# Attention, router and experts in one kernel: who splits the expert weights into two parts, and in which order GpSimd works

## The chip, the cores and the metric

The kernel runs on one core of a Trainium2 chip. The metric is the device time of one execution in microseconds (us), median of a few executions; lower is better. A core has five engines, each with its own instruction stream that it works through in order: TensorE (PE; its weight loads are listed as PEld), VectorE (DVE), ScalarE (ACT), GpSimd (POOL) and SyncE (SP), which here only issues transfers. Engines wait for each other by counting semaphores: an instruction stream that meets an unfulfilled wait stops there, with everything behind it.

## The reference

Four sequences of 512 tokens with 256 features. Linear attention, a residual and a layer norm, then a mixture of experts (8 experts, two per token) with a shared expert, again with a residual and a layer norm:

```
Q = relu(x Wq + bq) * decay;  K = relu(x Wk + bk) * decay;  V = x Wv + bv
KV = K^T V per head;  out = (Q KV) / (Q sum(K) + eps)
x  = layernorm(x + out Wo + bo)
w, ids = top 2 of softmax(x w_gate), made to sum to 1
routed = sum over the two choices of w * down_e(silu(gate_e(x)) * up_e(x))
shared = down_s(silu(gate_s(x)) * up_s(x))
out = layernorm(x + routed + shared)
```

## The kernel before

Products that need more accuracy than one pass are made of two-part numbers: a tensor `v` is kept as `hi` (v rounded to the fast float format, a copy into another type) and `lo = v - hi`, and `split3` (lines 329 to 331) issues three matmuls, hi*hi, hi*lo and lo*hi. Every operand of such a product is split once, by a copy and a subtraction.

The expert weights `wffn` (shared expert and eight experts, 9216 columns on 128 partitions) are split while attention runs. They come in 18 chunks of 512 columns (`NCH`, `CHUNK`). Chunk i is loaded by SyncE into one of two buffers, `stage[:, i % 2]`; `load_chunk` (line 252) first waits until chunk i-2 is split, as it lies in the same buffer. GpSimd does both halves of the split (`split_chunk`, line 1294): a copy to `wf_hi` (line 1298) and a subtraction to `wf_lo` (line 1300). Each adds one to the semaphore `wf_split`.

Attention runs over the four sequences b, software pipelined. In iteration b TensorE makes the key-value summary of b (`k_t_v`, line 371), the keys and values of b+1 in four tiles (`proj_kv`, L346 is the last matmul of each), reads out b (`attend`, L385), makes the queries of b+1 (`proj_q`), transposes the result of b (`o_transposed`, L398), and, from b = 1, transposes the normed tokens of b-1 (`x1_transposed`, L424), then projects (`proj_o`, L411 is its first matmul). ScalarE empties the banks in the same order: `kv_out` (L695, L696) for four tiles, `x1_apply` (L720, the norm of b-1), `split_x_hi` (L686, the hi part of the inputs of b+2), `q_out` (L703), `ot_hi_out` (L710, hi part of the transposed result) and `x1f_out` (L729, L732). VectorE computes `o_out`, `ot_lo_out` (L982), the moments (L1002), the top two of the router and the slots of the tokens (`slots`, L1070). `proj_o` waits for `ot_hi_out` and `ot_lo_out`, and `x1_transposed` for `x1_apply` and both `q_out`.

GpSimd's list (lines 1326 to 1358) is written out by hand. Besides the chunks, six in each of three iterations, it holds `split_x_lo` (L1290, the lo part of the inputs, which waits for `split_x_hi`), `x1_lo` (L1306), the small norm arithmetic `x1_norm` (L222 to L225), and `scatter`: per sequence eight indirect transfers (L1319) that write each token's row into the slots of its two experts in device memory. `landed` makes a scatter wait for earlier ones. Once all four sequences are scattered, SyncE loads tiles of 128 rows that belong to one expert (L297), TensorE transposes them (`e_transposed`, L588) and the expert loop of 40 tiles runs. Before it, TensorE works off as much of the shared expert as it can (`shared_gu`, `shared_dn`).

Of the kernel before, what the change touches and what calls it, by code (L numbers as in the profile page):

```python
# [17 lines left out]
NB, SEQ, D = 4, 512, 256  # L18
# [5 lines left out]
TB = SEQ // P  # L24
# [14 lines left out]
CHUNK = 512  # L39
# [5 lines left out]
EARLY_B = 2  # L45
AHEAD = 2
RING = 4

WORDS = NT // RING + 1
WORD_TILES = RING + 2  # L50
# [15 lines left out]
def build(nc, xT, x, watt, batt, bq, wffn, wgate, consts, out):  # L66
# [5 lines left out]
    with ctx:  # L72
# [114 lines left out]
        def x1t_bank(b, m):  # L187
# [6 lines left out]
            heat_ready b_cleared ones_ready bf_ready bias_in bias_ready cst_in small_in  # L194
            watt_in0 watt_in0b watt_in1 watt_in2 kvw_split qw_split ow_split
            xt_half_in xt_in0 xt_in1 xhi_half_out xlo_half_out xhi_ready xlo_first xlo_ready
            res_in0 res_in1 res_in2 res_in3 stage_in0 stage_in1 wf_split fill_made spare_in
            kv_mm kv_out q_mm q_out kvp_mm kvm_out num_mm o_out ot_mm ot_hi_out ot_lo_out
            y_mm r_out st_out mom_out nw_out nw_last_out x1_out
            x1t_mm x1f_out x1hi_out x1lo_out lg_mm lg_out  # L200
# [30 lines left out]
        def _(sp):  # L231
# [20 lines left out]
            def load_chunk(i):  # L252
                if i >= 2:

                    sp.wait_ge(S["wf_split"], 2 * (i - 1))
                sp.dma_start(stage[:, i % 2, :], wffn[:, i * CHUNK:(i + 1) * CHUNK]).then_inc(stage_in[i % 2], 16)

            for i in range(NCH):
# [65 lines left out]
        def _(pe):  # L324
# [201 lines left out]
            for b in range(NB):  # L526
                more = b + 1 < NB
                k_t_v(b)
                if more:
                    proj_kv(b + 1, 0)  # L530
                    proj_kv(b + 1, 1)
                    attend(b, range(0, 2))
                    if b >= 2:
                        ranks(b - 2)
                    proj_kv(b + 1, 2)
                    proj_kv(b + 1, 3)
                    attend(b, range(2, TB))
                    proj_q(b + 1, [0])
                    if b == 0:
                        o_transposed(b)  # L540
                        proj_q(b + 1, [1])
                    else:
                        proj_q(b + 1, [1])
                        o_transposed(b)
                        x1_transposed(b - 1)
                    proj_o(b)
                else:
                    pe.wait_ge(S["kv_out"], T)
                    pe.wait_ge(S["wf_split"], 2 * (EX // CHUNK))
                    shared_gu(0, 0, part=0)  # L550
                    attend(b, range(0, 2))
                    shared_gu(0, 0, part=1)
                    ranks(b - 2)
                    x1_transposed(b - 1)
                    attend(b, range(2, TB))
                    pe.wait_ge(S["x1f_out"], KD * (NB - 1))
                    shared_gu(0, 1, part=0)
                    o_transposed(b)
                    shared_gu(0, 1, part=1)
                    shared_gu(0, 2, part=0)  # L560
                    proj_o(b)
                if b >= 1:
                    router(b - 1)
# [51 lines left out]
                       True, True).then_inc(S["ey_mm"], 1)  # L615

            pe.wait_ge(S["te_out"], 1)
            pe.wait_ge(S["wf_split"], 2 * NCH)
            expert0, expert1, expert2 = experts_of(0)[RING - 1:]
            e_transposed(0, 0, 1)  # L620
            e_transposed(1, 1, 1)
# [43 lines left out]
        def _(act):  # L665
# [15 lines left out]
            def split_x_hi(b):  # L681
                act.wait_ge(xt_in[b % 2], 16 * (b // 2 + 1))
                if b >= 2:
                    act.wait_ge(S["q_mm"], KD * (b - 1))
                for k in range(KD):
                    last = copy(xt_hi[:, b % 2, k, :], xt_raw[:, b % 2, k, :])  # L686
                last.then_inc(S["xhi_ready"], 1)

            def kv_out(b, t):
                act.wait_ge(S["kv_mm"], b * TB + t + 1)  # L690
# [72 lines left out]
            for b in range(NB - 1):  # L763
                for t in range(TB):
                    kv_out(b + 1, t)
                if b >= 1:
                    x1_apply(b - 1)
                if b + 2 < NB:
                    split_x_hi(b + 2)
                if b == 0:  # L770
                    q_out(b + 1, [0])
                    ot_hi_out(b)
                    q_out(b + 1, [1])
                else:
                    q_out(b + 1)
                    ot_hi_out(b)
                if b >= 1:
                    x1f_out(b - 1)

            x1_apply(NB - 2)  # L780
            act.wait_ge(S["q_mm"], KD * NB)
# [483 lines left out]
        def _(pool):  # L1265
# [25 lines left out]
                                           xt_hi[:, b % 2, k, :].bitcast(F32), ALU.subtract)  # L1291
                last.then_inc(S["xlo_ready"], 1)

            def split_chunk(i):

                pool.wait_ge(stage_in[i % 2], 16 * (i // 2 + 1))
                c = slice(i * CHUNK, (i + 1) * CHUNK)
                g.tensor_copy(wf_hi[:, c], stage[:, i % 2, :]).then_inc(S["wf_split"], 1)
                pool.wait_ge(S["wf_split"], 2 * i + 1)
                g.tensor_tensor(wf_lo[:, c], stage[:, i % 2, :], wf_hi[:, c].bitcast(F32), ALU.subtract  # L1300
                                ).then_inc(S["wf_split"], 1)

# [3 lines left out]
                    g.tensor_tensor(x1t_lo[:, b, m, :], x1_t[:, m, :], x1t_hi[:, b, m, :].bitcast(F32),  # L1306
                                    ALU.subtract).then_inc(S["x1lo_out"], 1)

            def scatter(b, part):

                if part == 0:
                    pool.wait_ge(S["slots_out"], b + 1)
                    pool.wait_ge(S["tags_out"], 2 * (b + 1))
                    pool.wait_ge(S["x1_out"], TB * (b + 1))
                half = TB // 2
                first = b * TB + part * half
                for t in range(first, first + half):
                    for j in range(TOPK):
                        pool.indirect_dma_start(out=x_scat,  # L1319
                                                out_offset=bass.IndirectOffsetOnAxis(ap=slot[:, j, t:t + 1], axis=0),  # L1320
                                                in_=x1[:, t, :], in_offset=None).then_inc(S[f"scattered{b}"], 16)

            def landed(b, part):
                pool.wait_ge(S[f"scattered{b}"], 16 * TOPK * (TB // 2) * (part + 1))

            per = -(-NCH // (NB - 1))
            split_x_lo(1)
            done = 0
            for b in range(NB - 1):
                for n in range(per):  # L1330
                    if b == 2 and n == 4:
                        scatter(0, 0)
                        x1_lo(b - 1)
                        x1_norm(2)
                    split_chunk(done)
                    done += 1
                    if b == 2 and n == 4:
                        scatter(0, 1)
                    if n == 1 and b + 2 < NB:
                        split_x_lo(b + 2)  # L1340
                    if n == 5 and b == 0:
                        x1_norm(0)
                    if n == 3 and b == 1:
                        x1_lo(b - 1)
                        x1_norm(1)
            scatter(1, 0)
            x1_lo(NB - 2)
            x1_norm(3)
            landed(1, 0)
            scatter(1, 1)  # L1350
            landed(1, 1)
            scatter(2, 0)
            landed(2, 0)
            scatter(2, 1)
            landed(2, 1)
            scatter(3, 0)
            scatter(3, 1)
            x1_lo(NB - 1)

            def send(j, u):  # L1360
# [93 lines left out]
```

## Time and profile before

Three runs: median 259.64 us, 258.71 to 259.65. The profiled execution took 261.06 us, its span (first to last instruction) 259.2 us.

| | busy us | share | instructions |
|---|---|---|---|
| PE | 225.9 | 87% | 1416 |
| DVE | 150.5 | 58% | 512 |
| ACT | 121.9 | 47% | 314 |
| POOL | 149.5 | 58% | 169 |

The span has three stages: attention with the router until about 80 us, the first part of the shared expert until 134 us, the experts from 139 to 209 us, and the rest of the shared expert with the last norm. PE is busy nearly throughout; the share of an engine is an average over stages, so what an edit is worth is read from the waits in its own stage. A line of a timeline names the start and the duration in us, the engine, the line of the code, the operation, what it writes and reads, and in brackets how long the engine stood idle before it and which event ended that.

### The profile page before, as it was taken

How to read it: one execution, taken by the hardware profiler on the slowest of the kernel's cores; microseconds unless marked ns; L12 is line 12 of the kernel's file. 1: busy time of each engine (PE TensorE's matmuls, PEld its weight loads, DVE VectorE, ACT ScalarE, POOL GpSimd, SP SyncE). 2: the span in 40 equal slices, each digit the busy share in tenths (PEclk: the TensorE clock that was granted, in tenths of full speed). 3: DMA queues.
4: the chain of work that ended last, by engine and by line, in shares of the span. 5: the costliest groups of instructions: out<-in, count | busy, mean ns of one | idle time of the engine just before them, and what ended most of it. 6: DMA issues, size and time to landing. Idle time of an engine off the chain costs nothing.

```text
span 259.2 us, 5011 instructions
## 1 busy us (share of the span) xinstructions
PE 225.9 (87%) x1416; PEld 192.6 (74%) x1416; DVE 150.5 (58%) x512; ACT 121.9 (47%) x314; POOL 149.5 (58%) x169
## 2 busy tenths in 40 slices
PE   8999899799989799999973999999999999980730
PEld 3488798697878697889952988888888877870730
DVE  2942463358466569389633566666666513748991
ACT  3353604902741623830711566666666635444450
POOL 0171676898689888556681165555566540534750
PEclk9999999999999999999997799999999999998685
DMA  6944075222231120224433255555545208532134
GB/s 167 374 147 104 0 212 196 82 81 80 85 123 43 61 83 20 84 82 161 146 106 82 82 161 160 137 150 161 151 147 161 89 0 297 192 81 81 56 115 155
DMA packets 21579, 31.72 MB, mean 122 GB/s; under 512 B 3248, under 2 KB 14257, under 8 KB 21556
## 3 DMA queue, kind: packets, MB, share of 16 engines
q1 hardware_dynamic: 17552, 22.46, 28.5%
q0 software_dynamic: 3456, 8.43, 9.4%
q10 hardware_dynamic: 548, 0.53, 0.6%
q8 instruction: 13, 0.21, 0.4%
q14 instruction: 10, 0.08, 0.1%
HBM read 19.70 MB, written 12.76 MB: 125 GB/s over the span
## 4 chain that ended last, share of the span: by engine, by line
PE 49%; POOL 18%; DVE 10%; issue 8%; DMA 8%; ACT 4%; SPq 1%; POOLq 0%; DVEq 0%; ACTq 0%
PE bank L329 13%; PE bank L330 10%; PE bank L331 10%; POOL x_slots L1319 6%; PE bank L588 4%; POOL wf_lo L1300 3%; PE bank L491 3%; DMA stage<-in_wffn 3%; DMA x_slots<-x,slot 2%; DVE x L1214 2%; PE bank L516 2%; POOL x1t_lo L1306 2%; DVE stat_end L1227 2%; DMA k_sb<-y_pairs 2%; PE bank L609 2%
## 5 line engine op out<-in xcount | busy, mean ns | idle before, releaser
L1363 POOL DMA_INDIRECT y_pairs<-x_t,dst x40 | 38.9, 973 | 36.1 <-DVE dst L1172 28.9
L329 PE MATMUL bank<-wf_hi,ot_hi 128*128 x120 | 42.0, 350 | 1.5 <-issue 0.5
L1319 POOL DMA_INDIRECT x_slots<-x,slot x32 | 32.4, 1013 | 15.2 <-issue 8.3
L330 PE MATMUL bank<-wf_lo,ot_hi 128*128 x120 | 34.5, 288 | 0.0
L331 PE MATMUL bank<-wf_hi,ot_lo 128*128 x120 | 34.4, 286 | 0.0
L329 PEld LDWEIGHTS bank<-wf_hi,ot_hi 128*128 128x128 f32 x120 | 23.2, 194 | 8.3 <-issue 7.1
L329 PE MATMUL bank<-x1t_hi,wf_hi 128*128 128x512 f32 x64 | 26.2, 410 | 2.3 <-DVE xt_raw L1032 2.0
L331 PE MATMUL bank<-x1t_hi,wf_lo 128*128 128x512 f32 x64 | 25.3, 395 | 0.0
L330 PE MATMUL bank<-x1t_lo,wf_hi 128*128 128x512 f32 x64 | 25.2, 394 | 0.0
L1300 POOL TENSOR_TENSOR wf_lo<-stage,wf_hi 128x512 fp32r<-128x512 f32 x18 | 23.1, 1285 | 1.4
L330 PEld LDWEIGHTS bank<-wf_lo,ot_hi 128*128 128x128 f32 x120 | 23.5, 196 | 0.0
L331 PEld LDWEIGHTS bank<-wf_hi,ot_lo 128*128 128x128 f32 x120 | 23.3, 194 | 0.0
L1172 DVE SCALAR_TENSOR_TENSOR dst<-o_sb,te_f 128x1 f32 (+1 forms) x40 | 8.8, 220 | 22.8 <-ACT ot_hi L810 22.8
L695 ACT ACTIVATE k_sb<-bank,cst 128x256 f32<-128x256 f32 x16 | 7.7, 479 | 30.3 <-PE bank L346 28.5
L588 PE MATMUL bank<-cst,o_sb 128*128 128x128 f32 x80 | 16.8, 294 | 5.3 <-DMA o_sb<-x_slots 5.3
L815 ACT ACTIVATE q_t<-bank 128x128 f32<-128x128 f32 x40 | 11.1, 277 | 20.9 <-PE bank L331 20.9
L1032 DVE TENSOR_TENSOR xt_raw<-bank,xt_raw 128x512 f32<-128x512 f32 x16 | 10.9, 684 | 13.3 <-ACT xt_raw L739 13.2
L810 ACT CAST ot_hi<-bank 128x256 fp32r<-128x256 f32 x40 | 15.1, 377 | 4.9 <-PE bank L588 4.5
L1174 DVE TENSOR_TENSOR ot_lo<-bank,ot_hi 128x256 fp32r<-128x256 f32 x40 | 16.7, 418 | 0.0
L329 PE MATMUL bank<-wf_hi,wa_hi 128*128 128x256 f32 x32 | 9.9, 308 | 7.5 <-DVE wa_lo L1039 7.5
L825 ACT COPY x_t<-bank 128x256 f32<-128x256 f32 x40 | 14.9, 372 | 2.7 <-PE bank L331 0.7
L329 PEld LDWEIGHTS bank<-x1t_hi,wf_hi 128*128 128x128 f32 x64 | 12.1, 189 | 5.5 <-DVE xt_raw L1032 2.2
(178 smaller groups left out, 623.6 us busy)
## 6 DMA issues: line engine op xcount, KB each, us to landing
o_sb<-x_slots SPq DMA_DIRECT2D x40, 129.0 KB, 2.1
stage<-in_wffn SPq DMA_DIRECT2D x18, 256.0 KB, 2.7
x<-in_x SPq DMA_DIRECT2D x4, 512.0 KB, 6.8
out<-x SPq DMA_DIRECT2D x8, 256.0 KB, 2.5
xt_raw<-in_xT SPq DMA_DIRECT2D x3, 512.0 KB, 6.6
x_slots<-fill SPq DMA_DIRECT2D x9, 129.0 KB, 2.9
x<-in_watt SPq DMA_DIRECT2D x4, 256.0 KB, 6.1
k_sb<-y_pairs SPq DMA_DIRECT2D x2, 512.0 KB, 4.1
```

Of the source, the lines that this page charges most:

```text
L329: mm(o, w_hi, m_hi, start=start, stop=False, **more)
L330: mm(o, w_hi, m_lo, start=False, stop=False, **more)
L331: return mm(o, w_lo, m_hi, start=False, stop=stop, **more)
L588: last = nc.tensor.transpose(o[:, k * P:(k + 1) * P], xg[:, u, k * P:(k + 1) * P], ident)
L810: copy(xe_hi[:, u % 2, :, :], bank[(4, 7)[u % 2]][:, 0:KD * P].rearrange("p (k n) -> p k n", k=KD)).then_inc(S["xe_hi_out"], 1)
L815: activation(eg[:, u % 2, :], bank[u % 2][:, 0:IM], ACT.Silu).then_inc(S["eg_out"], 1)
L825: copy(ey[:, u, :], bank[5 + u % 2][:, 0:D]).then_inc(S["ey_out"], 1)
L1032: v.tensor_tensor(hf[:, i % 2, :], bank[2 * (i % 2) + 1][:, :], sg[:, i % 2, :], ALU.mult).then_inc(S["sh_out"], 1)
L1174: v.tensor_tensor(xe_lo[:, u % 2, :, :], bank[(4, 7)[u % 2]][:, 0:KD * P].rearrange("p (k n) -> p k n", k=KD), xe_hi[:, u % 2, :, :].bitca ...
L1300: g.tensor_tensor(wf_lo[:, c], stage[:, i % 2, :], wf_hi[:, c].bitcast(F32), ALU.subtract).then_inc(S["wf_split"], 1)
L1319: pool.indirect_dma_start(out=x_scat, out_offset=bass.IndirectOffsetOnAxis(ap=slot[:, j, t:t + 1], axis=0), in_=x1[:, t, :], in_offset=Non ...
L1363: pool.indirect_dma_start(out=y_scat, out_offset=bass.IndirectOffsetOnAxis(ap=dst[:, j:j + 1], axis=0), in_=ey[:, u, :], in_offset=None, b ...
```

## The change

ScalarE makes the hi part of all 18 chunks (`chunk_hi`): eight in iteration 0, eight in iteration 1 and the last two in iteration 2, placed between its other work: one behind each `kv_out`, one behind `split_x_hi`, one behind the (first) `q_out`, one behind `ot_hi_out`, one at the end. GpSimd only subtracts (`chunk_lo`), and `wf_split` now counts once per chunk. The two buffers stay, and so does the rule that chunk i is loaded when chunk i-2 is split. On GpSimd `split_x_lo(2)` stands behind the second subtraction, `split_x_lo(3)` behind the tenth, the norms and `x1_lo` at the ends of the groups of eight, and the scatters behind all chunks; they are issued in other portions, with a wait for landing after all eight of sequences 0 and 1.

```diff
 load_chunk(i):
-                    sp.wait_ge(S["wf_split"], 2 * (i - 1))
+                    sp.wait_ge(S["wf_split"], i - 1)
 scalar:
+            def chunk_hi(b, n):
+                i = b * PER + n                      # PER = 8
+                if i >= NCH:
+                    return
+                act.wait_ge(stage_in[i % 2], 16 * (i // 2 + 1))
+                copy(wf_hi[:, i * CHUNK:(i + 1) * CHUNK], stage[:, i % 2, :]).then_inc(S["wf_hi_out"], 1)
             for b in range(NB - 1):
                 for t in range(TB):
                     kv_out(b + 1, t)
+                    chunk_hi(b, t)
                 if b >= 1:
                     x1_apply(b - 1)
                 if b + 2 < NB:
                     split_x_hi(b + 2)
+                chunk_hi(b, 4)
                 if b == 0:
                     q_out(b + 1, [0])
+                    chunk_hi(b, 5)
                     ot_hi_out(b)
                     q_out(b + 1, [1])
                 else:
                     q_out(b + 1)
+                    chunk_hi(b, 5)
                     ot_hi_out(b)
+                chunk_hi(b, 6)
                 if b >= 1:
                     x1f_out(b - 1)
+                chunk_hi(b, 7)
 gpsimd:
-            def split_chunk(i):
-                pool.wait_ge(stage_in[i % 2], 16 * (i // 2 + 1))
+            def chunk_lo(i):
+                pool.wait_ge(S["wf_hi_out"], i + 1)
                 c = slice(i * CHUNK, (i + 1) * CHUNK)
-                g.tensor_copy(wf_hi[:, c], stage[:, i % 2, :]).then_inc(S["wf_split"], 1)
-                pool.wait_ge(S["wf_split"], 2 * i + 1)
                 g.tensor_tensor(wf_lo[:, c], stage[:, i % 2, :], wf_hi[:, c].bitcast(F32), ALU.subtract
                                 ).then_inc(S["wf_split"], 1)
...
             split_x_lo(1)
-            (18 chunks, six per iteration, with the norms, x1_lo and scatter(0) among them)
+            for n in range(PER):
+                chunk_lo(n)
+                if n == 1:
+                    split_x_lo(2)
+            x1_norm(0)
+            for n in range(PER, 2 * PER):
+                chunk_lo(n)
+                if n == PER + 1:
+                    split_x_lo(3)
+            x1_lo(0)
+            x1_norm(1)
+            for n in range(2 * PER, NCH):
+                chunk_lo(n)
+            scatter(0, [0, 1])
+            x1_lo(1)
+            x1_norm(2)
+            scatter(0, [2, 3])
+            landed(0, 4)
+            scatter(1, [0, 1])
+            x1_lo(2)
+            scatter(1, [2])
+            x1_norm(3)
+            scatter(1, [3])
+            landed(1, 4)
+            scatter(2, [0, 1])
+            landed(2, 2)
+            scatter(2, [2, 3])
+            landed(2, 4)
+            scatter(3, [0, 1, 2, 3])
             x1_lo(NB - 1)
```

Here `scatter(b, ts)` issues two transfers for each tile t in `ts`, and waits for the slots, tags and normed tokens of b where `ts` begins with 0.

## Rows read from the trace of the kernel before

**Rows 1.** Waits of PE from 20 to 140 us: total, times, longest.

```profile
PE bank L588 <- DMA o_sb<-x_slots: 4.8, 1, 4.8
PE bank L424 <- ACT x L720: 1.4, 1, 1.4
```

**Rows 2.** Waits of the SyncE queue from 40 to 75 us.

```profile
SPq L256 <- POOL wf_lo L1300: 30.4, 10, 6.1
```

**Rows 3.** Groups of GpSimd instructions: busy us, mean ns, idle before and releasers.

```profile
L1319 POOL DMA_INDIRECT x_slots<-x,slot x32 | 32.4, 1013 | 15.2 <-issue 8.3 <-DMA x_slots<-x,slot 4.8 <-DVE slot L1070 2.1
L1300 POOL TENSOR_TENSOR wf_lo<-stage,wf_hi 128x512 fp32r<-128x512 f32 x18 | 23.1, 1285 | 1.4
L1298 POOL CAST wf_hi<-stage 128x512 fp32r<-128x512 f32 x18 | 11.0, 612 | 5.8 <-DMA stage<-in_wffn 5.8
```

**Rows 4.** Timeline of GpSimd, 27 to 44 us.

```profile
27.89 2.54 POOL L1290 TENSOR_TENSOR xt_lo<-xt_raw,xt_hi 128x512 fp32r<-128x512 f32 x2 [7.27 <-ACT xt_hi L686]
...
31.07 1.28 POOL L1300 TENSOR_TENSOR wf_lo<-stage,wf_hi 128x512 fp32r<-128x512 f32 x1
...
35.14 0.61 POOL L1298 CAST wf_hi<-stage 128x512 fp32r<-128x512 f32 x1 [0.85 <-DMA stage<-in_wffn]
...
43.02 0.61 POOL L1298 CAST wf_hi<-stage 128x512 fp32r<-128x512 f32 x1 [1.62 <-DMA stage<-in_wffn]
```

**Rows 5.** Timeline of ScalarE, 22 to 50 us.

```profile
22.25 0.36 ACT L696 COPY v_sb<-bank 128x256 f32<-128x256 f32 x1
...
26.67 1.15 ACT L686 CAST xt_hi<-xt_raw 128x512 fp32r<-128x512 f32 x2
...
29.22 1.08 ACT L710 CAST ot_hi<-bank 128x512 fp32r<-128x512 f32 x2 [0.18 <-PE bank L398]
...
40.27 0.36 ACT L696 COPY v_sb<-bank 128x256 f32<-128x256 f32 x1
...
44.69 2.09 ACT L720 ACTIVATE x<-x,nw 128x256 f32<-128x256 f32 x4
...
47.70 1.26 ACT L703 ACTIVATE q_t<-bank,bq_sb 128x512 f32<-128x512 f32 x2
48.85 1.07 ACT L710 CAST ot_hi<-bank 128x512 fp32r<-128x512 f32 x2
```

**Rows 6.** Timeline of TensorE: first matmuls of two projections, and of the experts.

```profile
31.23 0.36 PE L411 MATMUL bank<-b_row,one_f 128*128 128x256 f32 x1 [0.67 <-issue]
...
50.97 0.35 PE L411 MATMUL bank<-b_row,one_f 128*128 128x256 f32 x1 [0.80 <-DVE ot_lo L982]
...
139.15 0.69 PE L588 MATMUL bank<-cst,o_sb 128*128 128x128 f32 x2 [4.83 <-DMA o_sb<-x_slots]
```

**Rows 7.** Timeline of VectorE: slots of sequence 0, moments of sequence 2.

```profile
68.98 0.21 DVE L1070 CAST slot<-slot_f 128x8 uint32<-128x8 f32 x1
...
77.73 0.38 DVE L1002 BATCH_NORM_AGGREGATE mv<-stat 128x2 f32<-128x6 f32 x4
```

**Rows 8.** Timeline of GpSimd, 81 to 135 us.

```profile
81.20 0.23 POOL L222 TENSOR_SCALAR nw<-mv 128x4 f32<-128x4 f32 x1
...
82.94 0.24 POOL L225 TENSOR_TENSOR nw<-nw 128x4 f32<-128x4 f32 x1
...
109.63 0.96 POOL L1319 DMA_INDIRECT x_slots<-x,slot  x1 [2.11 <-DMA x_slots<-x,slot]
...
133.50 0.96 POOL L1319 DMA_INDIRECT x_slots<-x,slot  x1 [0.30 <-issue]
```

**Rows 9.** Stretches: length, PE, PEld, DVE, ACT, POOL busy (count), granted clock, DMA share, GB/s.

```profile
139.00:142.00 3.00, 2.00 (x7) 1.21 (x8) 1.11 (x4) 0.74 (x2) 0.00 (x0) 0.50 0.46 130
```

**Rows 10.** Timeline of TensorE after its longest stop, 241 to 249 us.

```profile
241.25 0.55 PE L329 MATMUL bank<-wf_hi,wa_hi 128*128 128x256 f32 x1 [7.55 <-DVE wa_lo L1039]
...
244.38 0.39 PE L331 MATMUL bank<-wf_hi,wa_lo 128*128 128x256 f32 x1
...
248.44 0.28 PE L331 MATMUL bank<-wf_hi,wa_lo 128*128 128x256 f32 x1
```

More of the change, by code:

```diff
@@ L47 @@
 RING = 4
+PER = 8
 WORDS = NT // RING + 1
@@ L196, in build @@
             xt_half_in xt_in0 xt_in1 xhi_half_out xlo_half_out xhi_ready xlo_first xlo_ready
-            res_in0 res_in1 res_in2 res_in3 stage_in0 stage_in1 wf_split fill_made spare_in
+            res_in0 res_in1 res_in2 res_in3 stage_in0 stage_in1 wf_hi_out wf_split fill_made spare_in
             kv_mm kv_out q_mm q_out kvp_mm kvm_out num_mm o_out ot_mm ot_hi_out ot_lo_out
@@ L548, in _ @@
                     pe.wait_ge(S["kv_out"], T)
-                    pe.wait_ge(S["wf_split"], 2 * (EX // CHUNK))
+                    pe.wait_ge(S["wf_split"], EX // CHUNK)
                     shared_gu(0, 0, part=0)
@@ L617, in _ @@
             pe.wait_ge(S["te_out"], 1)
-            pe.wait_ge(S["wf_split"], 2 * NCH)
+            pe.wait_ge(S["wf_split"], NCH)
             expert0, expert1, expert2 = experts_of(0)[RING - 1:]
@@ L1307, in x1_lo, with scatter @@
                                     ALU.subtract).then_inc(S["x1lo_out"], 1)
-            def scatter(b, part):
-                if part == 0:
+            def scatter(b, ts):
+                if ts[0] == 0:
                     pool.wait_ge(S["slots_out"], b + 1)
@@ L1314, in scatter @@
                     pool.wait_ge(S["x1_out"], TB * (b + 1))
-                half = TB // 2
-                first = b * TB + part * half
-                for t in range(first, first + half):
+                for t in ts:
+                    i = b * TB + t
                     for j in range(TOPK):
                         pool.indirect_dma_start(out=x_scat,
-                                                out_offset=bass.IndirectOffsetOnAxis(ap=slot[:, j, t:t + 1], axis=0),
-                                                in_=x1[:, t, :], in_offset=None).then_inc(S[f"scattered{b}"], 16)
@@ L1323, in landed @@
-            def landed(b, part):
-                pool.wait_ge(S[f"scattered{b}"], 16 * TOPK * (TB // 2) * (part + 1))
-            per = -(-NCH // (NB - 1))
-            split_x_lo(1)
[L1328 to L1345, printed above, removed]
@@ L1346, in _ @@
-            scatter(1, 0)
-            x1_lo(NB - 2)
-            x1_norm(3)
[L1349 to L1357, printed above, removed]
+                                                out_offset=bass.IndirectOffsetOnAxis(ap=slot[:, j, i:i + 1], axis=0),
+                                                in_=x1[:, i, :], in_offset=None).then_inc(S[f"scattered{b}"], 16)
@@ new lines, in landed @@
+            def landed(b, n):
+                pool.wait_ge(S[f"scattered{b}"], 16 * TOPK * n)
+            split_x_lo(1)
+            for n in range(PER):
[11 more added lines that the diff above has]
+                chunk_lo(n)
```

## The prediction

> **What bounds the kernel now.** I read the waits of TensorE first, as it is busy 87% of the span. Between 20 and 140 us it stands for long only once: 4.8 us before the experts, until the tiles of scattered rows arrive [rows 1, 6]. A wait of 1.4 us for the norm of sequence 2 comes earlier [rows 1]. Everything else follows TensorE's own pace. Both waits hang on GpSimd. Its groups show what fills it [rows 3]: 18 casts of 0.612 us (11.0 us), 18 subtractions of 1.285 us, 32 scatters of 1.013 us with some 0.29 us ahead of each. The last scatter ends at 134.46 us [rows 8], and the experts begin 4.7 us behind it [rows 6]. So the change attacks the right engine. The waits of the SyncE queue, read next, show the other side: chunk loads wait for `wf_lo` ten times, 30.4 us in all [rows 2]. The two buffers make a ring: cast, subtraction, load, and only then the next cast but one. Before, GpSimd alone waited in that ring, and nothing that TensorE needs soon stood behind it. After, ScalarE waits in it, with `q_out` and `ot_hi_out` behind it in its list. That is the question here.
>
> **The terms of the ring.** A cast on ScalarE: `split_x_hi` casts two tiles of the same shape in 1.15 us [rows 5], so 0.6. A subtraction: 1.285 [rows 3]. A load: chunk 2's subtraction ends at 32.35 and chunk 4's cast starts on its arrival at 35.14 [rows 4], so 2.79 with the wait and the issue.
>
> **The first stop.** Times are those of the trace as long as nothing is late. ScalarE ends `kv_out` of the second tile at 22.61 [rows 5] and casts chunk 1 until 23.2; subtracted at 24.5, so chunk 3 is there at 27.25. Its cast ends at 27.85, `split_x_hi(2)` at 29.0 (27.82 before [rows 5]). GpSimd's list has `split_x_lo(2)` ahead of chunk 2's subtraction, and it waits for that event as it did before [rows 4]: 2.54 us, to 31.55. Chunk 2 is subtracted at 32.85, chunk 4 arrives at 35.65. ScalarE stands there from 29.0 on, with `q_out`, chunk 5 and `ot_hi_out(0)` behind. Then: cast to 36.25, `q_out` 0.63 (half of 1.26 [rows 5]) to 36.9, chunk 5 (subtraction of 3 at 34.15, load to 36.95) to 37.55. `ot_hi_out(0)` starts at 37.5 instead of 29.22 [rows 5]: 8.3 us late. `proj_o(0)` waits for it and moves from 31.23 [rows 6] to 39.5. TensorE stands 9 us.
>
> What that does to the clock is seen behind the stop of 7.55 us at 241.25 [rows 10]: 14 matmuls to 244.38 take 0.224 us each, the next 33 to 248.44 take 0.123, and at 139 us the granted clock reads 0.50, the lower level of 1.2 GHz [rows 9]. The first 15 cost 15 x 0.10 = 1.5 us more. I take 1.5 per stop (bounds 0, if the work behind is held by something else, and 3). Shift so far: 8.3 + 1.5 = 9.8.
>
> **The second stop**, in iteration 1, has the same form. Chunks 6 and 7 come behind the loads of the residual and the inputs: chunk 6 was there at 43.02 before [rows 4], its load is issued at about the same time, and `kv_out(2, 0)` now comes only near 48, so they are hidden. `kv_out(2, 1)` ends at 40.63 [rows 5] + 9.8 = 50.4. Chunk 9 is cast to 51.0 and subtracted to 52.3, chunk 11 loaded to 55.1 and cast to 55.7; the four instructions of `x1_apply(0)` take 2.0 (57.7), `split_x_hi(3)` 1.05 (58.8), `split_x_lo(3)` 2.54 (61.35), subtraction 10 1.285 (62.65), load 12 2.79 (65.4), its cast (66.0), both `q_out` 1.15 (67.15), chunk 13, loaded by then, 0.6 (67.75). `ot_hi_out(1)` stood at 48.85 [rows 5]: 18.9 late, and `proj_o(1)` with it, at 69.9 for 50.97 [rows 6]. TensorE stands again, mostly for `q_out`, some 9 us. With 1.5 for the clock: 20.4.
>
> **No third stop.** Only chunks 16 and 17 are left. Their loads are gated by subtractions 14 and 15, done within some 6 us of `ot_hi_out(1)`; `kv_out(3, 0)` is needed only after `proj_o(1)`, the router and `k_t_v`, near 80. `x1_lo(0)` and `x1_norm(1)`, placed behind chunk 15, are done near 79, for an `x1_apply(1)` near 87. If that cover were gone, each would cost its own 2 to 2.5 us.
>
> **What GpSimd gives back.** Free near 84, it waits for the slots of sequence 0, at 69.19 [rows 7] + 20.4 = 89.6. Four scatters (5.1), `x1_lo(1)` (2.54, as the same shape [rows 4]): 97.3. The moments of sequence 2, 78.11 [rows 7] + 20.4, are there at 98.5; the norm takes 2.0 (81.20 to 83.18 [rows 8]) and ends at 100.5, not 103.6. That removes TensorE's 1.4 us: its shift falls to 19.0. From there to the last scatter stand 28 scatters at 1.3 (36.4, less 0.3 for each of 7 bursts: 34.3), four landings at 2.11 [rows 8] (8.4), `x1_lo(2)` (2.5), `x1_norm(3)` (2.0) and some 1 us of starts: 48.2, so 148.7 against 134.46. The tiles arrive at 139.15 + 14.2 = 153.4. TensorE is ready at 134.3 + 19.0 = 153.3. So GpSimd's earlier scatters do remove the 4.8 us wait, but out of a delay of 19. TensorE then begins the experts at the full clock: the slow stretch of rows 9 falls away, about -1; ScalarE and VectorE still finish the last `shared_gu(2, 1)`, +0.8. Removing the casts frees 11.0 us of GpSimd, of which only this is felt.
>
> **Sum.** 14.2 - 1 + 0.8 = +14.0. Against the profiled execution, 261.06 us (span 259.2, 1.9 around it), that makes 275.1; it stands 1.4 above the median of the runs, so the forecast for the median is 259.6 + 14.0 = 273.6.
>
> Bounds: without a slower clock 2 x 1.5 less (270.6); with 3 per stop 3 more (276.6); if each of the six loads on the two chains took 1.2 us more (an estimate: GpSimd's waits for loads that had been under way for a while were 0.85 and 1.62 [rows 4]), 7 more (280). If GpSimd's scatters went at their bare 1.013 us, nothing less, as TensorE's own shift of 19.0 - 4.8 = 14.2 stands beside them.
>
> **Rivals.**
> 1. *One stop only* (10%). Iteration 1 has room, since TensorE's delay lets the loads run ahead. For it: chunks 8 and 9 are loaded near when they are wanted. Against: chunk 10's subtraction stands behind `split_x_lo(3)`, which waits for ScalarE itself. Shift 9.8 - 1.4 = 8.4 on TensorE, less 4.8 and 1 at the experts: +3, 262.5; half a second stop 268.
> 2. *Longer stops* (13%): loads slowed by the 1.5 MB behind chunk 5, or the clock low for longer: +18 to +21, 278 to 281.
> 3. *Faster* (5%). The ring never holds ScalarE: chunk 4 is there before 29.0. That is the point from which it decides; it would need chunk 2 subtracted by 26.2, ahead of `split_x_lo(2)`, and the list has it behind. Then GpSimd is 11 us lighter, scatters at 69.2 instead of 73.5 and the waits of 4.8 and 1.4 and about 1 of slow clock go: -7, 252.5. The Trainium skill speaks for it: "Perfetto Trace Analysis", section Optimizing GPSIMD Operations, prefers implementations on other engines, since GpSimd is generally slower. In rows the gain per cast is nil (0.612 on GpSimd, 0.6 on ScalarE), so it could only come from the freed list.
> 4. *No change* (3%): the stops fall into slack of TensorE that the trace doesn't show. It shows 0.67 us ahead of `proj_o(0)` [rows 6], not 8.
>
> **How the numbers follow.** The likeliest case (69%) is two stops, 270 to 277.5, forecast 273.6. The range 266.5 to 279.5 takes in most of the longer stops and the upper part of rival 1, and leaves out about 2 in 10. Rivals 1 and 2 are slower too. A difference of 0.5% (1.3 us) is about what a measurement of this kernel can tell from none. Faster 5%, same 3%, slower 92%.
>
> **What would show it.** In the trace after: ScalarE idle some 6 us before the casts of chunks 4 and 12 with the `stage` load as releaser; TensorE idle 9 us before `proj_o(0)` near 39.5, and again 9 before `x1_transposed(0)` near 67, each followed by half-rate matmuls; no wait of 4.8 us before the experts; last scatter near 149. If the cast of chunk 4 starts before 31, the prediction is wrong at its root; if `ot_hi_out(1)` is less than 14 us late, the second stop is.

## The result, and the profile after

The kernel after the change takes 278.64 us (median of 10 runs, 276.19 to 282.07); the kernel before 260.18 (median of 10). The ratio is 1.069, 95% interval 1.064 to 1.074. So the change costs 18.5 us where 14.0 were forecast; the time lies in the range given (266.5 to 279.5), above its likeliest case (270 to 277.5). The execution that was profiled took 281.89 us (span 280.0), 3.2 above the median and in the slower of two states that a kernel's executions fall into (mean granted clock 0.909, in the three shortest 0.934 or 0.935); the terms below are read from it, and beside them stands, where it matters, the run with a reordered tail, 277.34 us when profiled, whose code is the same up to the experts.

Waits of TensorE in the kernel after, 20 to 165 us (what waited, for whom: total, times, longest), then the same of ScalarE and of the SyncE queue up to 100 us:

```profile
PE bank L412 <- ACT ot_hi L719: 11.5, 1, 11.5
PE bank L425 <- ACT q_t L712: 9.9, 1, 9.9
...
PE bank L589 <- DMA o_sb<-x_slots: 0.7, 2, 0.4
...
ACT wf_hi L696 <- DMA stage<-in_wffn: 22.8, 9, 6.5
...
SPq L257 <- POOL wf_lo L1312: 57.4, 16, 11.0
```

Against [rows 1], the 4.8 us for the gathered tiles (`x_slots`) are down to 0.7 and the 1.4 us for the norm are gone; in their place stand 11.5 us at `proj_o(0)` and 9.9 at `x1_transposed(0)`, both for ScalarE. ScalarE itself stood 22.8 us for `stage`, and the chunk loads waited 57.4 us for the subtractions. The ring of [rows 2] now has TensorE hanging on it.

The chain of waits of the same run (start us, us, what) goes through that ring step by step:

```profile
23.34 0.53 ACT wf_hi L696
23.94 1.30 POOL wf_lo L1312
25.26 3.94 DMA stage<-in_wffn
...
29.75 1.15 ACT xt_hi L687 x2
30.96 2.49 POOL xt_lo L1305 x2
33.45 2.45 POOL wf_lo L1312 x2
35.92 4.35 DMA stage<-in_wffn
...
40.82 1.08 ACT ot_hi L719 x2
...
56.48 3.90 DMA stage<-in_wffn
...
67.83 2.64 DMA stage<-in_wffn
```

This is the forecast's first stop in its order: chunk 1's cast and subtraction, chunk 3's load, `split_x_hi(2)`, `split_x_lo(2)` ahead of the subtractions of chunks 2 and 3, chunk 5's load, `ot_hi_out(0)`, `proj_o(0)`. Only the two loads are longer than the 2.79 us taken for them: 3.94 and 4.35. The last two rows are the loads of the second stop, chunk 11's (3.90) and chunk 12's (2.64).

TensorE at the places of [rows 6], GpSimd at its last scatter of [rows 8], and the cast that stood longest on ScalarE (start us, us, engine, line, operation, idle before it and releaser):

```profile
42.82 0.55 PE L412 MATMUL bank<-b_row,one_f 128*128 128x256 f32 x1 [11.53 <-ACT ot_hi L719]
72.42 1.94 PE L425 MATMUL bank<-cst,x 128*128 128x128 f32 x8 [9.91 <-ACT q_t L712]
74.81 0.55 PE L412 MATMUL bank<-b_row,one_f 128*128 128x256 f32 x1 [0.45 <-DVE ot_lo L997]
158.32 0.44 PE L589 MATMUL bank<-cst,o_sb 128*128 128x128 f32 x2 [0.40 <-DMA o_sb<-x_slots]
161.58 0.58 PE L330 MATMUL bank<-wf_hi,ot_hi 128*128 x1 [2.04 <-DVE ot_lo L1189]
...
151.21 0.96 POOL L1330 DMA_INDIRECT x_slots<-x,slot  x1 [0.30 <-issue]
...
37.38 0.62 ACT L696 CAST wf_hi<-stage 128x512 fp32r<-128x512 f32 x1 [6.50 <-DMA stage<-in_wffn]
```

`proj_o(0)` is 11.6 us later than before, `proj_o(1)` 23.8, the first transposed tile of the experts 19.2; the last scatter ends at 152.17, 17.7 later. The new row is the fifth: TensorE has its tiles at 158.3 and then waits 2.04 us for VectorE. What the clock did there and behind the two stops (stretch, length, busy us and counts of PE, PEld, DVE, ACT, POOL, granted clock, DMA share, GB/s):

```profile
44.00:46.00 2.00, 2.00 (x12) 2.00 (x11) 0.42 (x1) 0.91 (x2) 0.24 (x1) 0.50 0.28 109
...
76.00:78.00 2.00, 2.00 (x12) 2.00 (x11) 0.42 (x1) 1.97 (x5) 1.19 (x1) 0.50 0.15 55
...
162.00:164.00 2.00, 2.00 (x11) 2.00 (x11) 0.29 (x1) 0.59 (x2) 0.00 (x0) 0.50 0.26 68
```

The clock is at the lower level (0.50, 1.2 GHz) after both stops, as in [rows 9, 10], and once more at the experts, for nearly 7 us (161 to 168).

### The profile page after: what moved, and what is told of

Same layout as the page of the kernel before. It is cut to its first block, busy times and chain, and to the rows that moved or that the text cites. A ratio compares the mean times of both kernels' runs of the same rounds, so it can differ in the third digit from the quotient of the medians.

```text
span 280.0 us, 5012 instructions
## 1 busy us (share of the span) xinstructions
PE 232.0 (83%) x1416; PEld 198.6 (71%) x1416; DVE 148.7 (53%) x512; ACT 131.3 (47%) x332; POOL 137.4 (49%) x151
## 4 chain that ended last, share of the span: by engine, by line
PE 61%; DVE 10%; DMA 8%; POOL 7%; ACT 6%; issue 5%; POOLq 0%; DVEq 0%; ACTq 0%; SPq 0%
PE bank L330 16%; PE bank L332 13%; PE bank L331 13%; DMA stage<-in_wffn 5%; PE bank L589 3%; PE bank L492 3%; PE bank L372 3%; POOL wf_lo L1312 2%; DVE x L1229 2%; PE bank L517 2%; PE bank L436 2%; POOL xt_lo L1305 2%; DVE stat_end L1242 2%; PE bank L610 2%; DMA k_sb<-y_pairs 2%
## 5 line engine op out<-in xcount | busy, mean ns | idle before, releaser
L1312 POOL TENSOR_TENSOR wf_lo<-stage,wf_hi 128x512 fp32r<-128x512 f32 x18 | 22.8, 1276 | 22.5 <-ACT wf_hi L696 22.5
L331 PEld LDWEIGHTS bank<-wf_lo,ot_hi 128*128 128x128 f32 x120 | 23.8, 198 | 0.1
L696 ACT CAST wf_hi<-stage 128x512 fp32r<-128x512 f32 x18 | 11.2, 622 | 22.9 <-DMA stage<-in_wffn 22.8
L997 DVE TENSOR_TENSOR ot_lo<-bank,ot_hi 128x512 fp32r<-128x512 f32 x8 | 5.2, 686 | 28.7 <-ACT ot_hi L719 28.7
L1187 DVE SCALAR_TENSOR_TENSOR dst<-o_sb,te_f 128x1 f32 (+1 forms) x40 | 8.8, 220 | 19.2 <-ACT ot_hi L825 19.2
L704 ACT ACTIVATE k_sb<-bank,cst 128x256 f32<-128x256 f32 x16 | 7.7, 480 | 23.3 <-PE bank L347 21.6
L1047 DVE TENSOR_TENSOR xt_raw<-bank,xt_raw 128x512 f32<-128x512 f32 x16 | 10.9, 684 | 12.5 <-ACT xt_raw L748 12.4
L1305 POOL TENSOR_TENSOR xt_lo<-xt_raw,xt_hi 128x512 fp32r<-128x512 f32 x6 | 7.5, 1274 | 20.2 <-ACT xt_hi L687 20.2
L412 PE MATMUL bank<-b_row,one_f 128*128 128x256 f32 x16 | 5.8, 365 | 13.1 <-ACT ot_hi L719 11.5
```

The lines of the kernel that those rows point to most:

```text
L331: mm(o, w_hi, m_lo, start=False, stop=False, **more)
L696: copy(wf_hi[:, i * CHUNK:(i + 1) * CHUNK], stage[:, i % 2, :]).then_inc(S["wf_hi_out"], 1)
L1047: v.tensor_tensor(hf[:, i % 2, :], bank[2 * (i % 2) + 1][:, :], sg[:, i % 2, :], ALU.mult).then_inc(S["sh_out"], 1)
L1305: last = g.tensor_tensor(xt_lo[:, b % 2, k, :], xt_raw[:, b % 2, k, :], xt_hi[:, b % 2, k, :].bitcast(F32), ALU.subtract)
```

## The experiments

The theory that all of them test: the loss is the ring of two buffers with ScalarE as a member. Each ratio is to the kernel before, timed in turn with it on the same chip.

**The place of one subtraction.** The forecast has `split_x_lo` standing ahead of the subtraction that frees the buffer. Here it comes two chunks later, in both iterations.

```
 chunk_lo(n)
-if n == 1:        split_x_lo(2)
+if n == 3:        split_x_lo(2)
...
-if n == PER + 1:  split_x_lo(3)
+if n == PER + 3:  split_x_lo(3)
```

> The changed kernel with one move on GpSimd: split_x_lo(2) behind the fourth subtraction instead of the second, split_x_lo(3) behind the twelfth instead of the tenth. Theory A (ScalarE stops in the ring of two buffers, because the subtraction that frees the buffer stands behind split_x_lo, which waits for ScalarE itself): chunk 4's load is issued some 5 us earlier; the stop before its cast falls from 6.5 us to 1 to 2.5, proj_o(0) is 4 to 6 us late instead of 11.6, proj_o(1) 10 to 13 instead of 24; the time 265 to 270. Theory B (the new order of scatters and norms costs the time) and theory C (18 casts are simply too much for ScalarE, 11 us in front of its bank emptying): no difference, 276 to 281.

Measured: 267.76 us, ratio 1.032 (1.025 to 1.040), 10.9 us less than after. Waits of TensorE in this run:

```profile
PE bank L412 <- ACT ot_hi L719: 5.2, 1, 5.2
PE bank L425 <- ACT q_t L712: 3.3, 1, 3.3
```

Both stops shrink together, 11.5 to 5.2 and 9.9 to 3.3: two positions in GpSimd's list carry more than half of the loss. The rest is the ring without it.

**Four buffers.** Everything of the change stays, but a load waits for the subtraction four chunks back. The two added buffers lie in rows of `x1` that are loaded late; `load_res(3)`, which fills these rows, therefore goes behind the last chunks.

```
+late = x1[:, T - TB:, :].rearrange("p t d -> p (t d)")
+stg = [stage[:, 0, :], stage[:, 1, :], late[:, 0:CHUNK], late[:, CHUNK:2 * CHUNK]]
...
-if i >= 2:    sp.wait_ge(S["wf_split"], i - 1)
+if i >= STG:  sp.wait_ge(S["wf_split"], i - STG + 1)
+elif i >= 2:  sp.wait_ge(S["ow_split"], 2)
...
-    load_res(2); load_res(3)
+    load_res(2)
...
+sp.wait_ge(S["wf_split"], NCH - 2)
+load_res(3)
```

> The changed kernel with four stage buffers instead of two (two of them lie in rows of x1 that are filled later, so the residual of sequence 3 is loaded behind the last chunks; chunk i is loaded when chunk i-4 is split). Theory A: loads are there before ScalarE comes to them, no stop over 2 us in iterations 0 and 1; ScalarE's casts alone cost proj_o(1) some 3 us, the scatters begin earlier, and the 4.8 us wait before the experts goes: 255 to 260, so at or under the kernel before. Theory B: 272 or more, as GpSimd's order is the same. Theory C: 270 or more, as ScalarE still makes all casts.

Measured: 260.09 us, ratio 0.998 (0.994 to 1.002), just above the range expected. The whole loss is gone, with the casts still on ScalarE:

```profile
PE bank L336 <- DVE ot_lo L1195: 2.0, 1, 2.0
PE bank L431 <- ACT q_t L718: 1.6, 1, 1.6
PE bank L418 <- ACT ot_hi L725: 1.3, 1, 1.3
```

So the ring is the cause. (The later `load_res(3)` alone doesn't explain it: in the run on the loads below, both `load_res` are moved with two buffers, and 277.4 us remain.) It isn't faster than before either, though its last scatter ends at 131.07, 3.4 us earlier than [rows 8]: ScalarE's casts still cost 1.3 and 1.6 us ahead of `ot_hi_out` and `q_out`, and the 2.0 us at the experts are there again.

**GpSimd's new order alone.** The casts go back to GpSimd, ahead of each subtraction; ScalarE casts no chunk.

```
-if i >= NCH:
-    return
+return
...
+pool.wait_ge(stage_in[i % 2], 16 * (i // 2 + 1))
+g.tensor_copy(wf_hi[:, c], stage[:, i % 2, :]).then_inc(S["wf_hi_out"], 1)
```

> The new order of GpSimd alone: it casts the 18 chunks itself, as before, and ScalarE none. Theory A: no ring in front of ScalarE's work; x1_norm(0) stands behind chunk 7 instead of chunk 5, some 4 us late, which TensorE sees once; the scatters stand as in the change: 258 to 264. Theory B: near the changed kernel, 272 to 281. Theory C: like the kernel before, 258 to 262.

Measured: 262.74 us, ratio 1.010 (1.006 to 1.014). TensorE has one long wait for it, and ScalarE's timeline shows where it is from:

```profile
PE bank L425 <- ACT q_t L711: 6.8, 1, 6.8
```

```profile
51.41 2.07 ACT L728 ACTIVATE x<-x,nw 128x256 f32<-128x256 f32 x4 [6.23 <-POOL nw L226]
```

`x1_norm(0)` stands behind chunk 7 in the new order (behind chunk 5 before), and `x1_apply(0)`, ahead of `q_out`, waits for it. With the casts on ScalarE this is hidden inside the second stop. So the order by itself costs about a seventh of the 18.5 us.

**TensorE kept busy in the stops.** 40 matmuls on zeros, whose results nothing reads, stand ahead of `proj_o(0)` and of `x1_transposed(0)`.

```
+def keep_busy(b):
+    pe.wait_ge(S["kv_out"], TB * (b + 2))
+    for _ in range(40):
+        mm(bank[0][:, :], heat[:, 0:P], heat[:, :], start=True, stop=True)
```

> The changed kernel with 40 matmuls on zeros (512 columns, into a bank that is free then) on TensorE ahead of proj_o(0) and of x1_transposed(0), so that it works through the two stops. The stops themselves stay. If the lower clock behind them costs what the rows show (2.3 us behind the first, 1.8 behind the second, and they add up), the granted clock stays at 1.00 there and the time falls by 3 to 5 us, to 274 to 276. Rival: what stands behind the stops is held by ScalarE and the loads anyway, and the time stays within 1.3 us of the changed kernel's 278.6.

Measured: 274.42 us, ratio 1.050 (1.041 to 1.060); 4.2 us less than after by the medians, 4.9 by the ratios. After the second stop the transposes and `proj_o(1)` run at full rate. Behind the first they don't: the zeros end 2.37 us too early there, and the clock is at 0.50 from 42 to 45 us.

```profile
41.84 0.55 PE L412 MATMUL bank<-b_row,one_f 128*128 128x256 f32 x1 [2.37 <-ACT ot_hi L727]
...
69.46 1.07 PE L430 MATMUL bank<-cst,x 128*128 128x128 f32 x8 [0.23 <-ACT q_t L720]
71.84 0.36 PE L412 MATMUL bank<-b_row,one_f 128*128 128x256 f32 x1 [1.32 <-DVE ot_lo L1005]
```

1.07 us for eight transposes where after had 1.94. So the expectation of a full clock held behind one stop of two. The clock's part of the loss is a few us; the waiting itself is the rest.

**One half of the casts, then the other.** First only chunks 0 to 7 are cast by ScalarE, and GpSimd casts 8 to 17 itself:

```
-if i >= NCH:
+if i >= PER:
     return
...
+if i >= PER:
+    pool.wait_ge(stage_in[i % 2], 16 * (i // 2 + 1))
+    g.tensor_copy(wf_hi[:, c], stage[:, i % 2, :]).then_inc(S["wf_hi_out"], 1)
```

> Only chunks 0 to 7 are cast by ScalarE; chunks 8 to 17 are cast by GpSimd, ahead of their subtractions; everything else is as in the kernel after. Theory A (each stop has a price of its own and the prices add): the first stop is all there, proj_o(0) some 11 us late and then at half clock, so TensorE waits about 11 us for ot_hi, and the second wait is not caused by a ring of loads any more: 268 to 273 us. GpSimd's norm(1) stands behind its own casts, which may leave x1_transposed(0) a wait of some us, as in the run with all casts on GpSimd (6.8 us there). Rival B (the second stop is only the rest of the first, carried on): then the whole loss is in the first half, 276 to 280 us. Rival C (the second stop decides alone, the first is swallowed later): 260 to 264 us.

Measured: 269.46 us, ratio 1.036 (1.032 to 1.041), as theory A has it: the first stop is all there, the second gone.

```profile
PE bank L412 <- ACT ot_hi L719: 10.2, 1, 10.2
...
PE bank L425 <- ACT q_t L712: 1.5, 2, 1.0
```

Then the converse, `if i >= NCH or i < PER: return` on ScalarE, and GpSimd casting the first eight:

> The converse: chunks 0 to 7 are cast by GpSimd, 8 to 17 by ScalarE. Theory A: no wait of TensorE for ot_hi at proj_o(0) (under 1.5 us), the second stop alone with its 8 to 10 us ahead of x1_transposed(0): 266 to 271 us; with the run of the first eight the two excesses over the kernel before then add up to about that of the kernel after (18 us). Rival B: nearly nothing is left, 260 to 263 us. Rival C: 275 us or more.

Measured: 276.27 us, ratio 1.065 (1.057 to 1.073). That misses theory A by 5 us and sums with the run before to more than the whole. TensorE's waits and a row of ScalarE's timeline say why:

```profile
PE bank L425 <- ACT q_t L712: 9.7, 1, 9.7
PE bank L330 <- ACT v_sb L705: 6.6, 1, 6.6
```

```profile
48.03 0.62 ACT L696 CAST wf_hi<-stage 128x512 fp32r<-128x512 f32 x1 [8.72 <-DMA stage<-in_wffn]
```

The 9.7 us of the second stop came as expected. The 6.6 us are a stop that no kernel had before: GpSimd casting and subtracting the first eight is slower than TensorE's first iteration, so chunk 8 is not loaded when ScalarE reaches it, right behind the first `kv_out`. So the run doesn't isolate the second stop; it makes one more of the same kind. The time lies where rival C had it, but the run of the first eight, 269.46 us, excludes C (260 to 264).

**The loads on the chain.** Why did chunks 3 and 5 take 3.9 and 4.4 us? The small fill of spare rows, issued between the loads of chunks 2 and 3, and `load_res(2)` and `load_res(3)` (512 KB each), issued right behind chunk 5's, go ahead of chunk 10's.

```
-if i == 3:
+if i == 10:
     sp.wait_ge(S["fill_made"], 1)
...
 if i == 6:
...
-    load_res(2); load_res(3)
...
+if i == 10:
+    load_res(2); load_res(3)
```

> The kernel after, with its spare fill (issued just ahead of chunk 3's load) and load_res(2) and load_res(3) (just behind chunk 5's) issued ahead of chunk 10's load. Theory D (chunks 3 and 5 landed late because those transfers shared the engines with them): chunk 3's and chunk 5's loads take 2.7 to 3.0 us each, proj_o(0) comes 2 to 2.5 us earlier and the time is 275 to 277 us. Rival E (a load issued while the one before it is under way is late whatever is behind it): both keep 3.3 to 4.4 us, and the time stays at 277.5 to 280 us.

Measured: 277.4 us, ratio 1.070 (1.063 to 1.078): from after's 278.64 it can't be told, and it lies between the ranges of the two theories. In the trace the issue of a load and the start of the cast that waited for it give its length; here chunk 3's and chunk 5's:

```profile
24.71 0.33 SPq L257 DMA_DIRECT2D stage<-in_wffn  x1
27.59 0.62 ACT L698 CAST wf_hi<-stage 128x512 fp32r<-128x512 f32 x1 [0.55 <-DMA stage<-in_wffn]
...
34.31 0.33 SPq L257 DMA_DIRECT2D stage<-in_wffn  x1
38.01 0.62 ACT L698 CAST wf_hi<-stage 128x512 fp32r<-128x512 f32 x1 [1.01 <-DMA stage<-in_wffn]
```

Chunk 3 takes 2.88 us; with the fill ahead of it it took 3.96 in after and 3.48 to 4.19 in four other runs. That speaks for theory D. Chunk 5 still takes 3.70 with 0.5 MB behind it instead of 1.5; in the run of the first eight, with all 1.5 MB behind it, it took 3.47. That is rival E's reading. Chunk 11, on the chain of the second stop, supports it too: it has neither fill nor bulk near it, is issued 1.64 us behind chunk 10, and took 3.92 in after, 3.38 with the reordered tail and 2.81 with TensorE kept busy. With such a spread one run without the fill doesn't show that the fill made chunk 3 late. Chunk 5 is issued 1.2 us behind chunk 4's load, which is still under way; chunk 4's own took 2.62 to 2.70 in after, here and in the run of the first eight. But chunk 3's 2.88 above was such a second load too (1.64 us behind). Why second loads take anything from 2.8 to 4.4 stays open.

**The experts' start, with four buffers.** Behind the last shared part, ScalarE's and VectorE's work on the first two tiles (`e_x_hi`, `e_x_lo`) comes ahead of the cast and the subtraction of the shared part, which nobody needs soon.

```
 shared_sg(2, 1)
-shared_hh(2, 1)
 e_x_hi(0, 0)
 e_x_hi(1, 1)
+shared_hh(2, 1)
...
-shared_lo(2, 1)
 e_x_lo(0, 0)
 e_x_lo(1, 1)
+shared_lo(2, 1)
```

> The four-buffer kernel, and at the experts' start ScalarE casts the first two tiles (e_x_hi(0), e_x_hi(1)) ahead of the cast of the last shared part (shared_hh(2,1)), and VectorE likewise subtracts e_x_lo(0) and e_x_lo(1) ahead of shared_lo(2,1). Theory F (the tail of shared_gu(2,1) on ScalarE and VectorE, 0.6 + 0.7 + 0.6 + 0.7 us behind TensorE's last shared matmul, sets the first expert matmul): TensorE's wait of 2.0 us for ot_lo falls to 0.7, the first expert matmul comes 1.2 to 1.3 us earlier, 258.6 to 259.2 us against 260.1 for four buffers alone. Rival G (the landing of the first two tiles, and the clock, set it): 259.8 to 260.4 us.

Measured: 256.59 us, ratio 0.987 (0.983 to 0.991): 3.5 less than four buffers alone by the medians, 2.8 by the ratios (the two were timed on different chips), and below the range of theory F, which had 0.9 to 1.5. First matmul of the experts here, in TensorE's timeline, and the stretch around it:

```profile
138.08 0.38 PE L336 MATMUL bank<-wf_hi,ot_hi 128*128 x1 [0.63 <-DVE ot_lo L1196]
```

```profile
138.00:140.00 2.00, 1.92 (x16) 1.92 (x17) 1.68 (x6) 0.97 (x3) 0.00 (x0) 1.00 0.47 132
```

The same two with four buffers alone:

```profile
139.97 0.58 PE L336 MATMUL bank<-wf_hi,ot_hi 128*128 x1 [2.02 <-DVE ot_lo L1195]
```

```profile
140.00:142.00 2.00, 2.00 (x9) 2.00 (x10) 0.04 (x1) 0.28 (x1) 0.00 (x0) 0.50 0.26 66
```

The wait falls by 1.4 us, and the clock doesn't fall at all (1.00 for 0.50). From the first transposed tile to the start of the last store of expert results (`y_pairs`) the profiled runs take 73.26 us with four buffers alone and 70.07 here; the 1.8 beyond the wait are put down to the clock, which no run changed by itself.

**The same reordering in the kernels after and before.** Two runs, the same edit.

> The kernel after, with only the order at the experts' start changed as in e7_tail (e_x_hi and e_x_lo of the first two tiles ahead of shared_hh(2,1) and shared_lo(2,1)). Theory F (in the kernel after, the tail of the last shared part sets the first expert matmul, and the wait that it makes costs the clock too): TensorE's wait of 2.0 us for ot_lo falls under 1 us, the granted clock around the experts' start stays above 0.9, and the time falls by what e7_tail gained over four buffers, 3.5 us: 274 to 276.5 us. Rival G (what e7_tail gained hangs on the four buffers): 278 to 279.5 us.

> The kernel before, with the same reordering at the experts' start and nothing else. Theory F (before the change this tail is hidden under TensorE's wait of 4.8 us for the first gathered tile): no difference, 259 to 260.3 us. Rival (the tail costs there as well): 256 to 258 us.

Measured: after with it, 277.26 us, ratio 1.067 (1.062 to 1.073); before with it, 259.18, ratio 0.999 (0.995 to 1.003). In before it changes nothing, as expected: there the tail was hidden. In after TensorE's wait falls from 2.0 to 0.8 us as expected, but the time by 1.4 only, which can't be told from none and lies between the ranges of F and G, and the clock did fall, though for a shorter time (it is back at 1.00 from 163):

```profile
158.20 0.38 PE L330 MATMUL bank<-wf_hi,ot_hi 128*128 x1 [0.77 <-DVE ot_lo L1190]
```

```profile
160.00:162.00 2.00, 2.00 (x12) 2.00 (x11) 1.11 (x5) 0.93 (x4) 0.00 (x0) 0.50 0.28 76
```

The stretch from the first transposed tile to the last store takes 73.42 us in the profiled run of after, 70.98 in this one, 71.89 in before. That is 2.4 us for the tail in this pair, but not in every execution. The run with moved loads has after's tail and nearly its wait, and its clock doesn't fall:

```profile
157.58 0.38 PE L332 MATMUL bank<-wf_hi,ot_hi 128*128 x1 [1.94 <-DVE ot_lo L1191]
```

```profile
158.00:160.00 2.00, 1.81 (x16) 1.57 (x14) 1.01 (x4) 1.07 (x5) 0.00 (x0) 1.00 0.26 68
```

Its stretch takes 71.36 us, 0.4 more than with the reordered tail.

**A faster version.** Four buffers, the reordered tail, and ScalarE's casts put where ScalarE is idle: behind `kv_out` only three per iteration, the others behind `ot_hi_out` and, in the second iteration, `x1f_out(0)`.

```
 kv_out(b + 1, t)
-chunk_hi(b, t)
+if t < 3: chunk_hi(b, t)
...
-chunk_hi(b, 4)
 if b == 0:
     q_out(b + 1, [0])
-    chunk_hi(b, 5)
     ot_hi_out(b)
     q_out(b + 1, [1])
+    chunk_hi(b, 3); chunk_hi(b, 4); chunk_hi(b, 5)
 else:
     q_out(b + 1)
-    chunk_hi(b, 5)
     ot_hi_out(b)
+    chunk_hi(b, 3); chunk_hi(b, 4)
-chunk_hi(b, 6)
 if b >= 1:
     x1f_out(b - 1)
+    chunk_hi(b, 5)
+chunk_hi(b, 6)
 chunk_hi(b, 7)
...
     split_x_lo(3)
-x1_lo(0)
+if n == PER + 4:
+    x1_lo(0)
```

> The kernel e7_tail, and ScalarE's casts stand where ScalarE has idle time: in the first iteration chunks 0 to 2 behind kv_out and 3 to 7 behind ot_hi_out(0) and the second half of q_out(1); in the second 8 to 10 behind kv_out, 11 and 12 behind ot_hi_out(1), 13 to 15 behind x1f_out(0); GpSimd's x1_lo(0) comes behind chunk 12. Theory A (what the casts cost, with the ring out of the way, is their own 0.62 us each on ScalarE ahead of ot_hi_out): TensorE's waits of 1.3 us for ot_hi at proj_o(0) and 1.6 us for q_t at x1_transposed(0) go, 256.5 to 258.0 us. Rival H (that time was idle on TensorE anyway, or the scatters of GpSimd set the end): 258.6 to 259.2 us, as e7_tail.

Measured: 253.96 us, ratio 0.977 (0.973 to 0.981): the fastest of all, 5.5 us under before, and 2.5 below the range of theory A. `proj_o(0)` starts after the same 0.67 us as in [rows 6]:

```profile
31.42 0.36 PE L418 MATMUL bank<-b_row,one_f 128*128 128x256 f32 x1 [0.67 <-issue]
49.27 1.06 PE L431 MATMUL bank<-cst,x 128*128 128x128 f32 x8 [0.54 <-ACT q_t L718]
...
125.64 0.96 POOL L1342 DMA_INDIRECT x_slots<-x,slot  x1 [0.30 <-issue]
```

The waits of 1.3 and 1.6 us fall to 0.67 and 0.54, and the last scatter starts 4.5 us earlier than with four buffers alone (130.11).

**The faster version without the change.** Is it the casts on ScalarE, or the ring? The kernel before, with GpSimd casting in its old order, gets four buffers and the reordered tail; the edits are those above.

> The kernel before with four buffers in the ring (two of them in rows of x1 that are loaded late, as in e2_four_buffers) and the reordered tail; GpSimd still casts and keeps its old order of chunks, norms and scatters. Theory I (it is the smaller load of GpSimd, and its new order, that bring the last scatter 5 us forward in e8_late_casts): the last scatter still ends at about 134 us, the wait for the first tile stays near 4.8 us, and the time is 258.5 to 260 us. Rival J (the ring and the tail alone make the faster version, the casts may stay on GpSimd): 254 to 257 us.

Measured: 256.54 us, ratio 0.988 (0.983 to 0.993). The time lies where rival J had it, not theory I. The profiled execution, 254.01 us, is the shortest of seven; the others took 256.33 to 256.75:

```profile
128.31 0.96 POOL L1327 DMA_INDIRECT x_slots<-x,slot  x1 [0.30 <-issue]
133.77 0.44 PE L594 MATMUL bank<-cst,o_sb 128*128 128x128 f32 x2 [0.41 <-DMA o_sb<-x_slots]
```

The last scatter starts 5.2 us earlier than in [rows 8] though GpSimd does all its old work (4.2 earlier than in before with the reordered tail, 132.53), and TensorE waits 0.41 us for the first tile, not 4.83 [rows 6]. What had held GpSimd back were not only its 11 us of casts, but also its own waits for the ring: the 5.8 us for `stage` [rows 3] are gone, and its last subtraction ends at 70.74 instead of 73.35. The other half of the 5.2 us isn't traced. The casts' move is worth the remaining 2.6 us (253.96 against 256.54; the two intervals don't touch, though the new order of GpSimd is in that difference as well, and one execution of seven was as short as the faster version's). The Trainium skill, "Perfetto Trace Analysis", section Optimizing GPSIMD Operations, prefers implementations on other engines because GpSimd is generally slower. Here the gain isn't from a faster cast (0.622 us on ScalarE in after, 0.612 on GpSimd [rows 3]) but from a shorter list, and it is there only once the ring is open.

## Why the prediction was right, and where it missed

Both stops, their places and their order were right: ScalarE stands 6.5 us ahead of the casts of chunks 4 and 12, TensorE at `proj_o(0)` and at `x1_transposed(0)`, and no third stop follows. The runs with four buffers, with `split_x_lo` later and with the first eight casts show that the ring is the cause, rather than argue it. Rival 3 (faster) fell at the point that was named for it: chunk 4 would have had to be there before 29.0, and its cast waits for it until 37.4. The time, 5.0 above the forecast, lies not in the likeliest case but where rival 2 (longer stops, 278 to 281) put it: the same two stops, each a little longer. Of its two reasons the 1.5 MB behind chunk 5 isn't borne out: with 1 MB of it moved away that load took 3.70 us. The other, a clock that stays low for longer, makes 1.1 us. Most of the excess in the stops is what the upper bound had allowed for: longer loads.

Term by term, in the profiled execution of after against that of before:

- *The first stop*, 8.3 forecast: `proj_o(0)` is 11.6 late, of which 0.7 is a later start of the whole run. The order held; mis-sized was the load, 2.79 in the sum, 3.96 for chunk 3 and 4.38 for chunk 5 (3.75 and 3.62 with the reordered tail, where `proj_o(0)` is 10.3 late). The sample was chunk 4's in [rows 4], a load issued with no other under way; chunks 3 and 5 were each issued behind another. The trace before held such a load as well, chunk 5's, and it took 3.19 us from its issue to its cast:

```profile
34.31 0.33 SPq L256 DMA_DIRECT2D stage<-in_wffn  x1
```

```profile
37.50 0.61 POOL L1298 CAST wf_hi<-stage 128x512 fp32r<-128x512 f32 x1 [0.40 <-DMA stage<-in_wffn]
```

  Chunk 3 also had the spare fill ahead of it in SP's queue, which the sum didn't count; the 1.1 us between 3.96 and 2.88 is an upper end for its price here, and isn't shown to be its doing, as told.
- *The clock*, 1.5 per stop: 25 matmuls at a pitch of 0.213 us where before had 0.12 cost 2.3 behind the first stop, and 1.8 behind the second. The bounds of 0 to 3 held both. Filling the stops with other matmuls gained 4.2 us, near 2.3 + 1.8; but that is not a measure of this sum, as the first stop was filled in part only.
- *The second stop*, 9.1 on top of that: 9.9. Chunk 11's load, again a second one, took 3.92 for 2.79; chunk 12's, with no other under way, 2.67. `proj_o(1)` is thus 23.8 late for 18.9 forecast: 0.7 of start, 2.6 of loads in the first stop, 0.8 of clock, 0.8 of the second stop. With the reordered tail it is 21.6 late.
- *GpSimd gives back*: the wait of 1.4 for the norm went, as said. The scatters end 17.7 later (14.2 said): they follow the later slots of sequence 0, 24.8 late for 20.4. TensorE itself is ready for the first tile only at 157.9, where 153.3 was forecast.
- *The experts' start*, -1 for the clock and +0.8 for a tail: this step failed. TensorE does wait for no tile any more, but the step expected it to begin the experts at the full clock. Behind the last shared matmul there are still the activation, the product, the cast and the subtraction of the shared part, and then the cast and the subtraction of the first tile. Before, they lay under the 4.8 us for the tiles; with that cover gone they are TensorE's wait (2.04, where 0.8 was taken), and the clock falls as it did before [rows 9], and for nearly 7 us. Against before the stretch of the experts got 1.5 us longer (73.42 for 71.89), not 0.2 shorter. The prediction priced the tail too low and took the clock for granted. The tail's part is shown: the reordering takes the wait to 0.63 with four buffers and to 0.77 in after. The clock's part is not a fixed price: with moved loads it stayed at 1.00 behind a wait of 1.94, and the stretch was 71.36, 0.5 shorter than before.

These come to 20.8 us for the profiled pair (281.89 against 261.06). The medians are 18.5 apart; the loads vary from run to run (chunk 5 took 4.38 in the profiled run of after, 3.62 with only the tail changed), and the clock at the experts fell in that run and not in the one with moved loads. Both may account for the difference between that run and the median, but no run was made to show it.

## What to carry to other kernels

An engine that takes instructions in order stops with all that stands behind the wait, so before a step is moved to one, ask which buffer it will wait for and which instruction in another engine's list gives that buffer back; a place two chunks later there was worth 11 of 18 us here. A ring of two that only an unhurried engine uses can look harmless in the trace; widening it came out at 3 us with the reordered tail even before any work was moved. Take the length of a load from one that stands as the loads on the chain will stand, behind another or not. And where a wait is going to vanish, add up the chain that it covered, and leave room for the clock.

## What the runs showed of the hardware

A chunk load of 256 KB took 2.6 to 2.7 us from issue to use when no other was under way as it was issued (chunks 4 and 12), and 2.8 to 4.4 when it was issued 1.2 to 1.7 us behind another (chunks 3, 5 and 11). At the experts' start the granted clock fell to 0.50 for nearly 7 us behind a wait of about 2 us, in the profiled runs of after and of four buffers alike. The length of the last wait alone doesn't decide that: the clock stayed at 1.00 with a wait of 1.26 in the fastest version and of 1.94 with moved loads, and fell with one of 0.77 in after with the reordered tail. What decides it was not tried.
